# Macaron layer (FFN, differential attention, FFN) on 8 cores: input loads, the first chunk's passes and low parts, the query scale and the first head's scores set in another order

## What was changed

- Both halves of x are loaded ahead of the first expert's Wg; before, the second half came after it.
- At the start ScalarE casts in the order z half 0, Wg, z half 1, Wu (before: Wg, Wu, z, z). VectorE makes the low parts in the order z half 0, Wg, z half 1, Wu; the low part of the first Wu moves there from GpSimd, and that of the first Wd moves from before the pass to behind the second chunk's `hidden`. The first chunk runs high x high, high weight x low z, low weight x high z, with a wait of its own before each pass. The throwaway transposes before, between and after the first z transposes are 26, 4, 4 in place of 16, 2, 7.
- The factor 1/8 of the scores goes into ScalarE's cast of Wq, and the low part of Wq is made by VectorE (one operation of 128x512 for each of the four pieces) and not by GpSimd; the two copies of z scaled by 1/8 (GpSimd) are gone.
- The first projections of the attention come in the order K0, Q0, K1, Q1. A score adds the pass with the low K second and the pass with the low Q third, and for the first tile of a head TensorE waits for the high parts first and for each low part only ahead of its pass.
- The cast and the split of the second pass's first Wd move from the last chunk of the first pass to behind it: the cast behind ScalarE's copies of the output, the split to slot 10 of the attention.

```diff
--- before.py
+++ after.py
@@ -108,7 +108,6 @@
     bv_s = m.sb("bv_s", [P, PAIRS])
     BIAS_ROWS = 2 * H + PAIRS + 1
     bias_rows = m.sb("bias_rows", [BIAS_ROWS, P])
-    z8_hi, z8_lo = m.sb("z8_hi", [P, S], F32R), m.sb("z8_lo", [P, S], F32R)
     raw_lam, minus_lam, one_minus_lam = m.sb("raw_lam", [P, 1]), m.sb("minus_lam", [P, 1]), m.sb("one_minus_lam", [P, 1])
     gamma_b, beta_b = m.sb("gamma_b", [P, 1, E]), m.sb("beta_b", [P, 1, E])
 
@@ -144,9 +143,8 @@
     x_in = [m.sem(f"x_in{half}") for half in range(HALVES)]
     loaded = [m.sem(f"loaded{s}") for s in range(RING)]
     first_in = [m.sem(f"first_in{k}") for k in range(3)]
-    w_first_pool = m.sem("w_first_pool")
     w_hi_done, w_first, w_split, w_hi_dve = m.sem("w_hi_done"), m.sem("w_first"), m.sem("w_split"), m.sem("w_hi_dve")
-    in_bias, in_rows, rows_turned, z8_done = m.sem("in_bias"), m.sem("in_rows"), m.sem("rows_turned"), m.sem("z8_done")
+    in_bias, in_rows, rows_turned = m.sem("in_bias"), m.sem("in_rows"), m.sem("rows_turned")
     a_hi_done, a_lo_done, bias_done = m.sem("a_hi_done"), m.sem("a_lo_done"), m.sem("bias_done")
     stats_done, mean_done, var_done, rstd_done = m.sem("stats_done"), m.sem("mean_done"), m.sem("var_done"), m.sem("rstd_done")
     z_done, zT_done, z_hi_done, z_lo_done = m.sem("z_done"), m.sem("zT_done"), m.sem("z_hi_done"), m.sem("z_lo_done")
@@ -190,7 +188,7 @@
     DOWN = 4
 
 
-    IDLE_TURNS = [(16, 2, 7), (22, 3, 7), (45, 2, 7)]
+    IDLE_TURNS = [(26, 4, 4), (22, 3, 7), (45, 2, 7)]
 
     def chunk(w, g):
         return w[:, g // FC % RING, g % FC * P:(g % FC + 1) * P]
@@ -199,7 +197,7 @@
 
         e, r = divmod(c, FC)
         u = NE * f + e + 1
-        return (u, (0, 1, None, 2)[r]) if c < NC and r != 2 and e > 0 and u < PASSES * NE else None
+        return (u, (0, 1, None, 2)[r]) if c < NC and r != 2 and e > 0 and u < PASSES * NE and (f, c) != (0, NC - 1) else None
 
     def loads(u):
 
@@ -212,8 +210,8 @@
 
 
 
-    FIRST = [("k", 0), ("k", 1), ("q", 0), ("q", 1)]
-    FIRST_BANK = [psT[:].rearrange("p k q -> p (k q)"), psA[1][:, 0], psO[:], psM[:]]
+    FIRST = [("k", 0), ("q", 0), ("k", 1), ("q", 1)]
+    FIRST_BANK = [psT[:].rearrange("p k q -> p (k q)"), psO[:], psA[1][:, 0], psM[:]]
     HV = H // 2
 
     M_AT = {2 * n + 1: ("v", n) for n in range(2 * J)}
@@ -264,6 +262,7 @@
     DVE_STEPS = COPIED_LAST + 1
     LATE_U = NE + 1
     LATE_STEP = {20: 0, 24: 1, 28: 2}
+    LAST_SPLIT = 10
 
     def slot_due(i, lag):
         return i - lag if 0 <= i - lag < SLOTS else None
@@ -330,8 +329,7 @@
         def load_use(u):
             s = u % RING
             if u == RING:
-                sp.wait_ge(w_first, 2)
-                sp.wait_ge(w_first_pool, 1)
+                sp.wait_ge(w_first, 3)
             elif u > RING:
                 sp.wait_ge(w_split, lo_count(u - RING))
             sp.dma_start(raw[0][:, s], Wg[u % NE]).then_inc(loaded[s], DMA)
@@ -367,8 +365,8 @@
             sp.dma_start(x_a[:, tiles[half]], X_v[:, tiles[half]]).then_inc(x_in[half], DMA)
 
         load_x(0)
+        load_x(1)
         sp.dma_start(raw[0][:, 0], Wg[0]).then_inc(first_in[0], DMA)
-        load_x(1)
         sp.dma_start(raw[1][:, 0], Wu[0]).then_inc(first_in[1], DMA)
         sp.dma_start(raw[2][:, 0].rearrange("p (c n) -> p c n", c=FC), Wd[0].rearrange("(c p) n -> p c n", p=P)).then_inc(first_in[2], DMA)
         load_use(1)
@@ -413,7 +411,7 @@
             for c in range(NC):
                 if (due := split_due(f, c)) is not None:
                     split_low(*due)
-                if f == 0 and c - 1 in A_STEP:
+                if f == 0 and c - 1 in A_STEP and A_STEP[c - 1][0] != "q":
                     split_attention(A_PIECES.index(A_STEP[c - 1]), A_STEP[c - 1])
 
         def mix(i):
@@ -437,20 +435,16 @@
         pool.wait_ge(ident_done, 3)
         for norm in NORMS[0:2]:
             norm_scale(norm)
-        pool.wait_ge(w_hi_done, 2)
-        nc.gpsimd.tensor_tensor(w_lo[1][:, 0], raw[1][:, 0], f32(w_hi[1][:, 0]), ALU.subtract).then_inc(w_first_pool, 1)
         for k in range(3):
             split_low(1, k)
         feed_forward(0)
         for norm in NORMS[2:4]:
             norm_scale(norm)
-        pool.wait_ge(z_hi_done, 2 * HALVES)
-        nc.gpsimd.tensor_scalar(z8_hi[:], f32(z_hi[:]), SCORE_SCALE, 1.0, ALU.mult, ALU.mult).then_inc(z8_done, 1)
-        pool.wait_ge(z_lo_done, 2 * HALVES)
-        nc.gpsimd.tensor_scalar(z8_lo[:], f32(z_lo[:]), SCORE_SCALE, 1.0, ALU.mult, ALU.mult).then_inc(z8_done, 1)
         for i in range(SLOTS + MIX):
             if (past := slot_due(i, MIX)) is not None:
                 mix(past)
+            if i == LAST_SPLIT:
+                split_low(NE, 2)
             if i in LATE_STEP:
                 split_low(LATE_U, LATE_STEP[i])
         for norm in NORMS[4:]:
@@ -504,6 +498,11 @@
             dve.wait_ge(bias_done, 6)
             nc.vector.tensor_scalar(bv_s[:], psT[:, 0, 2 * H:2 * H + PAIRS], one_minus_lam[:], None, ALU.mult).then_inc(bias_done, 1)
 
+        def split_q(n, piece):
+            source, hi, lo = piece_of(piece)
+            dve.wait_ge(a_hi_done, n + 1)
+            nc.vector.scalar_tensor_tensor(lo, source, SCORE_SCALE, f32(hi), ALU.mult, ALU.subtract).then_inc(a_lo_done, 1)
+
         def hidden(g):
             wait(dve, h_lo_done, g - 1)
             dve.wait_ge(gate_done, g + 1)
@@ -520,8 +519,12 @@
                     hidden(NC * f + c)
                 if c >= 1:
                     low_h(NC * f + c - 1)
+                if f == 0 and c == 1:
+                    low_first(2)
                 if f == 0 and c == TAKE_ROWS:
                     small_biases()
+                if f == 0 and c - 1 in A_STEP and A_STEP[c - 1][0] == "q":
+                    split_q(A_PIECES.index(A_STEP[c - 1]), A_STEP[c - 1])
             for half in range(HALVES):
                 at = tiles[half]
                 dve.wait_ge(dT_back, HALVES * f + half + 1)
@@ -652,12 +655,12 @@
 
         for half in range(HALVES):
             norm_stats(("z", 0, half), lambda j: x_a[:, j])
-        norm_z(("z", 0, 0), lambda j: x_a[:, j])
+        for half in range(HALVES):
+            norm_z(("z", 0, half), lambda j: x_a[:, j])
+        low_z(0, 0)
         low_first(0)
-        norm_z(("z", 0, 1), lambda j: x_a[:, j])
-        low_z(0, 0)
         low_z(0, 1)
-        low_first(2)
+        low_first(1)
         feed_forward(0, x_a, x_b)
         first_norms(1, x_b)
         attention()
@@ -677,7 +680,8 @@
         def high_attention(n):
             source, hi, _lo = piece_of(A_PIECES[n])
             act.wait_ge(a_in[n], DMA)
-            nc.scalar.activation(hi, source, ACT.Copy).then_inc(a_hi_done, 1)
+            scale = SCORE_SCALE if A_PIECES[n][0] == "q" else 1.0
+            nc.scalar.activation(hi, source, ACT.Copy, scale=scale).then_inc(a_hi_done, 1)
 
         def high_z(n, half):
             act.wait_ge(zT_done, HALVES * n + half + 1)
@@ -706,6 +710,8 @@
             act.wait_ge(d_done, NC * (f + 1))
             for half in range(HALVES):
                 nc.scalar.activation(turn_T[:, cols[half]], psD[:, cols[half]], ACT.Copy).then_inc(dT_copied, 1)
+            if f == 0:
+                split_high(NE, 2)
 
         def high_m(use, psM_=psM[:]):
             kind, k = use
@@ -770,10 +776,10 @@
 
         act.wait_ge(ident_done, 3)
         nc.scalar.activation(act_warm[:], ident[:, 0:1], ACT.Silu)
+        high_z(0, 0)
         split_high(0, 0)
+        high_z(0, 1)
         split_high(0, 1)
-        high_z(0, 0)
-        high_z(0, 1)
         for u, k in ((0, 2), (1, 0), (1, 1), (1, 2)):
             split_high(u, k)
         feed_forward(0)
@@ -804,17 +810,28 @@
                                             is_transpose=True)
                 last.then_inc(zT_done, 1)
 
+        def first_gate_up():
+            pe.wait_ge(w_hi_done, 1)
+            nc.tensor.matmul(psG[0], chunk(w_hi[0], 0), z_hi[:], start=True, stop=False)
+            pe.wait_ge(z_lo_done, HALVES)
+            nc.tensor.matmul(psG[0], chunk(w_hi[0], 0), z_lo[:], start=False, stop=False)
+            pe.wait_ge(w_first, 1)
+            nc.tensor.matmul(psG[0], chunk(w_lo[0], 0), z_hi[:], start=False, stop=True).then_inc(g_done, 1)
+            pe.wait_ge(w_hi_done, 2)
+            nc.tensor.matmul(psU[0], chunk(w_hi[1], 0), z_hi[:], start=True, stop=False)
+            nc.tensor.matmul(psU[0], chunk(w_hi[1], 0), z_lo[:], start=False, stop=False)
+            pe.wait_ge(w_first, 2)
+            nc.tensor.matmul(psU[0], chunk(w_lo[1], 0), z_hi[:], start=False, stop=True).then_inc(u_done, 1)
+
         def gate_up(g, low_ready):
             wait(pe, gate_done, g - 1)
             three_pass(nc, psG[g % 2], chunk(w_hi[0], g), chunk(w_lo[0], g), z_hi[:], z_lo[:], True, True, low_ready).then_inc(g_done, 1)
-            if g == 0:
-                pe.wait_ge(w_first_pool, 1)
             wait(pe, hid_done, g - 1)
```

(26 more changed lines are left out.)

## The program it belongs to

```python
S, E, H, D = 512, 128, 16, 64          # one sequence per core, 8 experts, F = 512
def ffn(x):                            # all 8 experts, summed
    acc = 0
    for wg, wu, wd in zip(Wg, Wu, Wd):
        acc = acc + (silu(x @ wg) * (x @ wu)) @ wd
    return acc
def attn(x):
    Q, K, V = x @ Wq + bq, x @ Wk + bk, x @ Wv + bv        # Wq, Wk: (H, E, 2*D); Wv: (H, E, D)
    A1 = Q[..., :D] @ K[..., :D].T / sqrt(D)
    A2 = Q[..., D:] @ K[..., D:].T / sqrt(D)
    Y = concat_heads((softmax(A1) - lam * softmax(A2)) @ V) @ Wo + bo
    return (layernorm(Y) * gamma + beta) * 0.2
x = x + 0.5 * ffn(layernorm(x))
x = x + attn(layernorm(x))
x = x + 0.5 * ffn(layernorm(x))
```

## The kernel as it stood

| | |
|---|---|
| time, median of 3 runs | 339.52 us (339.38 to 339.58) |
| the profiled execution's own time | 339.66 us |
| its span (slowest core, 7) | 337.7 us; all cores 335.4 to 337.7 |
| granted TensorE clock by core | 0.987 to 1.000 |
| PE busy | 319.3 us (95%) |
| DVE, ACT, POOL busy | 261.5 (77%), 259.8 (77%), 227.7 us (67%) |
| chain that ended last | PE 81%, DVE 12%, ACT 4%, DMA 1%, issue 1% |
| DMA | 16.73 MB, 49 GB/s from HBM over the span |

### Profiler output for the unedited kernel

One profiled execution on the slowest core, in us unless ns is written; L12 is line 12 of the kernel. 1 busy time (PEld: TensorE's weight loads), 2 busy tenths in 40 slices (PEclk: granted clock), 3 DMA queues, 4 the chain that ended last, 5 costly groups with the idle time before them and its releaser, 6 DMA issues.

```text
span 337.7 us, 5193 instructions; the slowest of 8 cores (335.4 to 337.7 us)
## 1 busy us (share of the span) xinstructions
PE 319.3 (95%) x1643; PEld 215.8 (64%) x1643; DVE 261.5 (77%) x491; ACT 259.8 (77%) x566; POOL 227.7 (67%) x210
## 2 busy tenths in 40 slices
PE   4899999998879899999999999999898999999995
PEld 4788788886545555555555555555456788888884
DVE  3576898886689987899988889888895676666663
ACT  3578888885489897999989899899954277777762
POOL 2535789996269797899999888879961134444510
PEclk9699999999999999999999999999999999999999
DMA  6583656533000000000020000000000003222000
GB/s 169 162 209 99 170 150 147 160 93 96 0 1 1 2 0 2 1 0 2 9 85 3 0 2 1 1 2 0 2 0 4 0 0 95 93 93 93 3 0 31
DMA packets 21532, 16.73 MB, mean 50 GB/s; under 512 B 3289, under 2 KB 17410, under 8 KB 21506
## 3 DMA queue, kind: packets, MB, share of 16 engines
q1 hardware_dynamic: 21506, 16.41, 17.3%
HBM read 16.14 MB, written 0.26 MB: 49 GB/s over the span
## 4 chain that ended last, share of the span: by engine, by line
PE 81%; DVE 12%; ACT 4%; DMA 1%; issue 1%; SPq 0%; POOL 0%; DVEq 0%; ACTq 0%
PE psA L874 13%; PE psA L35 9%; PE psA L36 9%; PE psA L39 9%; PE psO L900 8%; PE psT L891 8%; PE psY L35 5%; PE psY L39 5%; PE psY L36 5%; DVE neg_max L545 3%; PE psM L35 3%; PE psM L39 2%; PE psM L36 2%; DVE e L552 2%; DMA x_a<-in_L_attn_X_dram 1%
## 5 line engine op out<-in xcount | busy, mean ns | idle before, releaser
L545 DVE TENSOR_REDUCE neg_max<-psA 128x1 f32<-128x512 f32 x128 | 82.0, 682 | 12.3 <-PE psA L874 11.8
L728 ACT ACTIVATE e<-psA,neg_max 128x512 f32<-128x512 f32 x128 | 87.3, 696 | 3.9 <-DVE neg_max L545 3.6
L511 DVE TENSOR_TENSOR e<-psA,e 128x512 f32<-128x512 f32 x64 | 44.3, 691 | 37.9 <-ACT e L689 31.0
L430 POOL TENSOR_TENSOR e<-e 128x512 f32<-128x512 f32 x48 | 63.2, 1317 | 5.9 <-POOL e L426 0.5
L689 ACT ACTIVATE e<-psA 128x512 f32<-128x512 f32 x64 | 38.4, 599 | 27.4 <-PE psA L39 26.8
L424 POOL TENSOR_SCALAR e<-e,recips 128x512 f32<-128x512 f32 x48 | 42.3, 882 | 17.1 <-DVE recips L549 16.8
L735 ACT ACTIVATE room<-psT 128x512 f32<-128x512 f32 x60 | 36.6, 610 | 9.1 <-PE psT L891 8.8
L891 PE MATMUL psT<-ident,e 128*128 128x128 f32 x240 | 39.3, 286 | 0.1
L891 PEld LDWEIGHTS psT<-ident,e 128*128 128x128 f32 x240 | 25.2, 140 | 21.9 <-issue 20.1
L404 POOL TENSOR_TENSOR wd_lo<-raw_d,wd_hi 128x512 fp32r<-128x512 f32 x15 | 19.6, 1305 | 26.8 <-ACT wd_hi L675 26.8
L404 POOL TENSOR_TENSOR wg_lo<-raw_g,wg_hi 128x512 fp32r<-128x512 f32 x15 | 22.8, 1518 | 19.9 <-ACT wg_hi L675 19.9
(11 more groups left out here) (167 smaller groups left out, 730.4 us busy)
## 6 DMA issues: line engine op xcount, KB each, us to landing
raw_g<-in_L_ffn_Wg_dram SPq DMA_DIRECT2D x16, 256.0 KB, 2.9
raw_u<-in_L_ffn_Wu_dram SPq DMA_DIRECT2D x16, 256.0 KB, 3.4
raw_d<-in_L_ffn_Wd_dram SPq DMA_DIRECT2D x16, 256.0 KB, 4.2
room<-in_L_attn_Wq_dram SPq DMA_DIRECT2D x4, 256.0 KB, 6.2
room<-in_L_attn_Wk_dram SPq DMA_DIRECT2D x4, 256.0 KB, 6.4
room<-in_L_attn_Wv_dram SPq DMA_DIRECT2D x2, 256.0 KB, 6.1
room<-in_L_attn_Wo_dram SPq DMA_DIRECT2D x2, 256.0 KB, 5.4
x_a<-in_L_attn_X_dram SPq DMA_DIRECT2D x2, 128.0 KB, 3.5
```

Source lines behind the costliest of these rows:

```text
L430: nc.gpsimd.tensor_tensor(e1[:, i % E1], e1[:, i % E1], e2[:, i % E2], ALU.add).then_inc(probs_pool, 1)
L511: nc.vector.tensor_tensor(hid[:, g % 2], psU[g % 2], gate[:, g % 2], ALU.mult).then_inc(hid_done, 1)
L545: nc.vector.tensor_reduce(neg_max[:, i % E1, n:n + 1], psA[i % 2][:, n], axis=AX_X, op=ALU.max, negate=True).then_inc(max_done, 1)
L728: nc.scalar.activation(e, psA[i % 2][:, n], ACT.Exp, bias=neg_max[:, i % E1, n:n + 1], accum_out=sums[:, i % E1, n:n + 1]).then_inc(exp_do ...
```

## Forecast, written ahead of the run

The prediction took TensorE to bound the kernel, so its start and the waits at the seams count: 339.5 - 3.3 - 0.8 - 0.3 + 0.3 = 335.4 us, between 333.6 and 337.8 in 8 cases of 10.

## Timing with the edit

The edit cost 0.55% of the run time.

| | before | after |
|---|---|---|
| time, median of the undisturbed executions | 339.5 us | 341.7 us |
| ratio after to before, 95% interval | | 1.0055 (1.0038 to 1.0072) |
| profiled execution: time, spans of the cores | 339.66 us, 335.4 to 337.7 us | 341.69 us, 335.6 to 339.5 us |
| third expert's loads issued, by core | 10.2 to 12.2 us | 16.3 to 17.1 us |
| the last of them landed, by core | 17.1 to 18.8 us | 21.7 to 25.1 us |

The kernel became 0.55% slower, about 1.9 us by the ratio, where 4.1 us less was forecast. On the slowest cores the first feed-forward pass alone ends 2.6 us later; the seams behind it win some of it back.

The account below looks back on a forecast made before the run.

Parts of the forecast that it names:

- an earlier start: First feed-forward pass: both x halves loaded first, chunk 0 ends near 11 us, TensorE's stream gapless sooner; -3.3 us.
- shorter seams: Waits between passes: first score starts once TensorE has filled Q1, -0.8 us; last down projections wait less, -0.3 us.
- small additions: Wq's four low parts on VectorE, one attention split on GpSimd, third expert's loads about 1 us later; +0.3 us.
- this very delay: Wd's later low part delays the third expert's loads by about 1 us; counted within the +0.3 us.
- two other additions: Four low parts of Wq on VectorE, about 0.7 us each, and one attention split on GpSimd; within +0.3 us.
- four casts ahead of the first Silu: ScalarE's queue at the start: four casts precede its first Silu, so not all of the earlier start comes through.
- The risk that was named: VectorE at 40 to 60 us cannot hold 2.8 us more, start meets uncast weights; 340.5 us, slower given 0.04.
- Its second half: First feed-forward pass: the earlier start runs into weights not yet cast; part of the 340.5 us case.
- that rival: The strongest way to a slower kernel: VectorE too full and weights not yet cast, 340.5 us; slower given 0.04.

## Looking back

### Why the prediction was wrong

The forecast was 335.4 us, from an earlier start (-3.3), shorter seams (-1.1) and small additions (+0.3). The kernel takes 341.7 us, 0.55% more than before.

**The main cause.** The change moves one operation of 0.7 us, the low part of the first Wd, behind the second chunk's `hidden` (the product of Silu and up projection) on VectorE. The third expert's loads wait for it, since they overwrite the same raw buffers. They are issued at 17.00 and not at 12.16 us on the slowest cores; the DMA engines move nothing from 11.5 to 17 us, where they moved 176 GB/s before. The weights land at 24.8 and not at 18.8 us, ScalarE stands 5.3 us at their cast with the next Silu behind it, and TensorE stands for 2.57 us. Moved alone in the kernel before, that operation made it 1.3% slower (343.0 to 345.1 us). Put back alone in the changed kernel, it took the wait away on every core, and the one undisturbed execution took 338.99 us, 2.7 us below the 341.7 of the whole change.

**The step that failed: the size of a delay, and a stall left out of the sum.** The forecast named this very delay, sized it at about 1 us, and counted it with two other additions at +0.3 us of time. The delay is 4.8 us: `hidden` waits for the Silu, the Silu stands behind the second expert's three casts on ScalarE, those wait for its weights, which land at 11.3, and on VectorE the first chunk's low part, 1.45 us long, comes in between as well. The room was small: in the kernel before, the third expert landed 0.7 to 2.6 us ahead of its cast, by core. Its last load took as long from issue to landing as before, give or take (5.1 to 6.7 us by core before, 3.9 to 7.3 after; 5.8 and 7.0 on the slowest cores), so the late issue came through nearly whole: the landing on the slowest cores is 6.0 us later, 4.8 of them the issue and 1.2 the longer transfer.

**The second step that failed: what the earlier start is worth.** The forecast gave it 3.3 us. TensorE's own start came as said: first matmul at 7.89 and not 11.62, chunk 0 done at 10.1 where "near 11" was forecast, clock 1.00 on the slowest core in its first chunks. The forecast counted four casts ahead of the first Silu, but no wait for the weights of three of them. These land at 11.3 us (10.9 on the slowest core before; 10.6 to 11.4 over all cores of both kernels), so the Silu moved by 0.36 us (13.28 to 12.92), and TensorE spent most of the rest standing for 2.11 us. Three cores of the kernel before already showed the limit: they began at 8.2 to 9.2 us and not at 11.62, began chunk 7 only 2.2 to 2.4 us earlier than the slowest core, and their spans were 335.4 to 335.8 against 337.7 us. With the first two Silus put ahead of those casts, and the Wd operation back in its place, the kernel took 336.9 us, 0.8% below before (0.9898 to 0.9943 of it), and chunk 7 began 2.1 us earlier than before. So the start was worth about 2 us and not 3.3, and the change had it only once both orders were put right. The Trainium skill's page "TensorE: Matmul & The Clock Gate" (Part 1, "Architectural detail") says that the queues of ScalarE and VectorE are strict FIFO; the trace agrees for ScalarE: the Silu of chunk 5, whose gate projection was done near 20, begins at 25.40, half a microsecond behind the cast at 24.86 that stood 5.3 us for its data.

**The low clock.** It is real and small beside the stall. Behind its 2.57 us without work the slowest core's matmuls come every 0.43 us from 26.63 to 29.18 and every 0.23 us from then on: the granted clock is 0.50, the level of 1.2 GHz, until 29, and then the full one, 2.4 GHz. With throwaway transposes in both gaps of the changed kernel no core fell to it and the time stayed at 342.0 us; the slowest cores were again those whose third expert landed last, and the clock had added 0.8 us (313.5 against 312.65 us from chunk 7 to the end). In the kernel with the Wd operation put back the clock weighs more, since nothing else is left to set the slowest core: three cores at 336.1 to 337.1 us, against 334.4 to 335.3 on all eight with 16 transposes ahead of chunk 2. The same page of the Trainium skill ("Loop structure matters more than you think") warns that a long wait for DMA between matmuls drops the clock; the trace agrees on this core, though the wait is for a Silu that stands behind the DMA. Not every wait had this price: on core 5 of the changed kernel the clock stayed at 1.00 behind 2.11 us.

**The seams: right in kind, nearly in size.** The first score starts sooner by 1.1 us (0.8 forecast), counted from the end of the first pass: its 1.0 us wait for the low Q is gone. The last down projection's wait fell from 0.6 to 0.4 us (0.3 less was forecast). The attention gives 0.6 us back between slots 14 and 17, in a wait for a low Q at 133.29 us. The 1.28 us split that was moved to GpSimd's slot 10 begins 11 us ahead of it, at 121.91; whether it is the cause was not tried and stays open.

**The risk that was named.** The forecast's way to a slower kernel was VectorE, too full for four more low parts. That did not happen: TensorE is busy 20.00 of 20 us at 40 to 60 us and VectorE 17.02. Its second half, an earlier start that runs into weights that are not yet cast, is near to the 2.11 us wait behind the second expert's casts, but the loss did not come from the start: the kernel before, with its old start and only the Wd operation moved, stalls as well. So the number of that rival, 340.5 us, came close to the 341.7 by luck.

### What to carry to other kernels

When an operation moves, list who waits for its semaphore before pricing it: a 0.7 us operation that nobody on TensorE needed for microseconds held the only signal that frees a buffer for the next load, and its delay came back as a stall of TensorE 6.5 us behind the late issue. Set the delay against the room there is, from the landing to the first use in the trace of before: here 0.7 to 2.6 us, by core. An operation's new time is that of the last wait ahead of it in its queue, followed through the other engines' queues to a landing, and not its place in the program. The cores of one execution differ in when they start, so compare them before pricing an earlier start. It is worth no more than the first data-bound operation behind it in any in-order queue: look for the first wait on a DMA there, and put the work that has its data ahead of it.

### What was not expected of the hardware

- The third expert's 0.75 MB, issued at nearly the same time by all eight cores (16.3 to 17.1 us), was ready for its first cast 4.8 us behind the first issue on core 6 and 8.2 us on core 4. Chunk 7 began 3.0 us apart by core (23.27 to 26.30 us), and the time follows the slowest. From the last of the three issues to landing it is 3.9 to 7.3 us by core, in the kernel before 5.1 to 6.7, and there no core waited for them.
- The first cast of the second expert began at 10.6 to 11.4 us on all cores and in both kernels, although the loads ahead of it changed places: their order moved z by 2 us and the second expert by nothing that can be seen.
